# Four attention layers on one core: a shorter first load, filler matmuls in prologue and epilogue, and a normalisation step cut in two

## The edit

Three things. The weights and constants of the first layer (7 transfers) have a semaphore of their own, w0_dma, and are loaded first; all engines wait for these alone ahead of FIRST. The other 18 transfers and the row of ones are issued by SyncE behind its steps of FIRST, and TensorE waits for them ahead of the loop. SyncE waits for pen3_in ahead of FIRST, since the first mask shares a tile with the one that pen3 is made from. The normalisation's step LNa is cut: bn_stats and bn_aggr stay in LNa, and VectorE's wait for GpSimd and the two tensor_scalar move into a new step, LNr. The order strings are new. In the loop the string gives the same sequence as before, with each LNr directly behind its LNa, and 52 W steps as before. FIRST has 53 W steps where it had none, LAST has 43 where it had none, and some steps of both stand at other places; in LAST some LNr stand one to five steps behind their LNa.

```diff
--- before.py
+++ after.py
@@ -78,7 +78,7 @@
 
 
 def norm(s, v):
-    return [("LNa", s, v, 0), ("LNb", s, v, 0)]
+    return [("LNa", s, v, 0), ("LNr", s, v, 0), ("LNb", s, v, 0)]
 
 
 def feed(s, v):
@@ -133,25 +133,27 @@
 
 
 ORDER = (
-    "8404888588800815888481554800186800880088080888160116006202121202012212012220107222211240133303401313"
-    "3131333106387300003370773601756570177106761717707617100177001611707810017678877068777188781070171172"
-    "2202012122180201206227260282721113332613033131033033177381308330603014171610107010055008001400022202"
-    "0222012112221111102102282210131013304333313010313367331853703707603878418001701577800160878107076277"
-    "6200271821202201271716117120216828782882071221123363773073108373130131331803333037001016717071771101"
-    "1671171777"
+    "8400488858880081158884815548001868008800880808881601160062021212020122120122201072222112401333034001"
+    "3133131333106387300003370773600175657017711067617177076171001770016111707810017678877068777188781070"
+    "1711722202012122180201206227260282721113332613033131033003317738130833006030141711610110701005500800"
+    "1400022202022201211222111110210228221013101330043333130103133673318537037076038784180017011577800160"
+    "8781070762776200271821202201271716117120216828782882071221123363773073108373130013133180333303700101"
+    "671170717711011671171777"
 )
 
 
 FIRST_ORDER = (
-    "00001001011111111001111010111101101101100110011101101111111011101110111101011110101111111011111111"
+    "8800888888001081808888811018101811108811110881011118808881101810010111081111081011111880811810180111"
+    "108811110881011108188881101881811108818111188818111"
 )
 
 
 LAST_ORDER = (
-    "1454054010155400000000011111001122210120022202221210323301322213233301140333140133333051010100100510"
-    "1011110010010010001011110121122020102222021221302330122231312301033333011333303011010414111500000000"
-    "5011111002122100122212002221210233031224231133321033331103333305100114511000000001011110012112202100"
-    "22202212210323301232211323310333311303333011010010101110011"
+    "8841014058415001545800080008008880118180102181212102100222022122103233012322123133103331303103303834"
+    "0510100011014101010101811800801808810100808058101201122021188110210220222211203330322212103331130310"
+    "3031333380830101011018114148855100000080008811001121122112010022202122210333201222132133304031133301"
+    "0533333010115188811004008080088081018118801102012210221022022221120333012322113233103331310333330011"
+    "0110010011110110"
 )
 
 
@@ -182,6 +184,7 @@
                          if t.kind == "PV0" or (t.kind == "PV" and t.n % 2 == 0)}
         self.summed_no = {(t.s, t.a, t.n): no for no, t in enumerate(t for t in steps if t.kind == "C")}
         self.last_use = {(t.kind, t.s, t.a, t.n): t.u + USES[t.kind] - 1 for t in steps if t.kind in USES}
+        self.norm_no = {(t.s, t.a): t.l for t in steps if t.kind == "LNa"}
         self.pen0_no = {t.s: no for no, t in enumerate(t for t in steps if t.kind == "PEN0")}
         self.k0_no = {}
         self.kq_no = {}
@@ -382,6 +385,7 @@
         out_dma = each("out_dma", lambda seg, s: 16 * count(seg, s, "OUT"))
         primed = ctx.enter_context(nc.semaphore("primed"))
         settled = ctx.enter_context(nc.semaphore("settled"))
+        w0_dma = ctx.enter_context(nc.semaphore("w0_dma"))
         w_dma = ctx.enter_context(nc.semaphore("w_dma"))
         const_ready = ctx.enter_context(nc.semaphore("const_ready"))
         flag_step = ctx.enter_context(nc.semaphore("flag_step"))
@@ -391,11 +395,13 @@
         v_cleared = ctx.enter_context(nc.semaphore("v_cleared"))
 
         N_CONST = 15
-        weights = [(w0q, "w0q", KT), (w0k, "w0k", KT), (w0v, "w0v", KT), (w0o, "w0o", FT), (w1o, "w1o", KT),
+        weights0 = [(w0k, "w0k", KT), (w0q, "w0q", KT), (w0v, "w0v", KT), (w0o, "w0o", FT)]
+        weights = [(w1o, "w1o", KT),
                    (w2q, "w2q", KT), (w2k, "w2k", KT), (w2v, "w2v", KT),
                    (w2o, "w2o", KT), (w3q, "w3q", KT), (w3k, "w3k", KT), (w3v, "w3v", KT), (w3o, "w3o", KT),
                    (w4q, "w4q", KT), (w4k, "w4k", KT), (w4v, "w4v", KT), (w4o, "w4o", KT)]
-        N_W = 16 * (len(weights) + 2 + 3 + 3)
+        N_W0 = 16 * (len(weights0) + 3)
+        N_W = 16 * (len(weights) + 2 + 3)
         mask3 = mask0
 
         def last_unit(w, s, a):
@@ -493,24 +499,13 @@
 
         @block.sync
         def _(sp):
-            for tile, name, n in weights:
-                sp.dma_start(tile[:, :, :], t[name].rearrange("(k p) n -> p k n", p=P)).then_inc(w_dma, 16)
-            sp.dma_start(wf[:, :, :], t["w1f"]).then_inc(w_dma, 16)
-            sp.dma_start(wg[:, :, :], t["w1g"]).then_inc(w_dma, 16)
-            sp.dma_start(cols[:, :], t["cols"]).then_inc(w_dma, 16)
-            sp.dma_start(ident[:, :], t["ident"]).then_inc(w_dma, 16)
-            sp.dma_start(mask3[:, :, :], t["mask3"].rearrange("(t p) k -> p t k", p=P)).then_inc(w_dma, 16)
-            for tile, name in ((w1q, "w1q"), (w1k, "w1k"), (w1v, "w1v")):
-                sp.dma_start(tile[:, :], t[name]).then_inc(w_dma, 16)
+            sp.dma_start(mask3[:, :, :], t["mask3"].rearrange("(t p) k -> p t k", p=P)).then_inc(w0_dma, 16)
+            sp.dma_start(ident[:, :], t["ident"]).then_inc(w0_dma, 16)
+            sp.dma_start(cols[:, :], t["cols"]).then_inc(w0_dma, 16)
+            for tile, name, n in weights0:
+                sp.dma_start(tile[:, :, :], t[name].rearrange("(k p) n -> p k n", p=P)).then_inc(w0_dma, 16)
             sp.wait_ge(primed, 1)
-            sp.wait_ge(flag_step, 4)
-            sp.wait_ge(const_ready, N_CONST)
-            ones = ones_row.bitcast(F32).unsqueeze(1).to_broadcast([1, PAIRS, S])
-            for s in two:
-                for j in range(2):
-                    at = 64 * j + MAX_ROW
-                    sp.dma_start(k_wide[s][at:at + 1, :, :].bitcast(F32), ones).then_inc(ones_in, 16)
-            sp.wait_ge(ones_in, 16 * 4)
+            sp.wait_ge(pen3_in, 1)
 
             def load_first(w, s):
                 s_, _, ago = half_before(s, L0A)
@@ -574,7 +569,9 @@
                         if a == L1:
                             for j in range(2):
                                 at = 64 * j + PENALTY_ROW
-                                sp.dma_start(q_st[s][at:at + 1, :, :].bitcast(F32), ones).then_inc(q_dma[s].sem, 16)
+                                sp.dma_start(q_st[s][at:at + 1, :, :].bitcast(F32),
+                                             ones_row.bitcast(F32).unsqueeze(1).to_broadcast([1, PAIRS, S])
+                                             ).then_inc(q_dma[s].sem, 16)
                         sp.wait_ge(kq_hi[s].sem, kq_hi[s].at(w, w.seg.kq_no["Q", s, a] + 1))
                         for term, part in ((0, Q_HI), (2, Q_HI), (1, Q_LO)):
                             if part == Q_LO:
@@ -597,6 +594,19 @@
                                      ).then_inc(out_dma[s].sem, 16)
 
             steps(When(FIRST, 0, 0))
+            for tile, name, n in weights:
+                sp.dma_start(tile[:, :, :], t[name].rearrange("(k p) n -> p k n", p=P)).then_inc(w_dma, 16)
+            sp.dma_start(wf[:, :, :], t["w1f"]).then_inc(w_dma, 16)
+            sp.dma_start(wg[:, :, :], t["w1g"]).then_inc(w_dma, 16)
+            for tile, name in ((w1q, "w1q"), (w1k, "w1k"), (w1v, "w1v")):
+                sp.dma_start(tile[:, :], t[name]).then_inc(w_dma, 16)
+            sp.wait_ge(const_ready, N_CONST)
+            ones = ones_row.bitcast(F32).unsqueeze(1).to_broadcast([1, PAIRS, S])
+            for s in two:
+                for j in range(2):
+                    at = 64 * j + MAX_ROW
+                    sp.dma_start(k_wide[s][at:at + 1, :, :].bitcast(F32), ones).then_inc(ones_in, 16)
+            sp.wait_ge(ones_in, 16 * 4)
             sp.wait_ge(primed, 2)
             with sp.Fori(0, TURNS - 1) as i:
                 steps(When(BODY, i, 1))
@@ -654,7 +664,7 @@
             mm = nc.tensor.matmul
             turn = nc.tensor.transpose
             pe.wait_ge(primed, 1)
-            pe.wait_ge(w_dma, N_W)
+            pe.wait_ge(w0_dma, N_W0)
             pe.wait_ge(const_ready, N_CONST)
 
             pe.wait_ge(pen3_in, 1)
@@ -910,6 +920,7 @@
                     ins.then_inc(misc_full[b].sem, 1)
 
             steps(When(FIRST, 0, 0))
+            pe.wait_ge(w_dma, N_W)
             pe.wait_ge(primed, 2)
             with pe.Fori(0, TURNS - 1) as i:
                 steps(When(BODY, i, 1))
@@ -921,7 +932,7 @@
         def _(act):
             fn = nc.scalar.activation
             act.wait_ge(primed, 1)
-            act.wait_ge(w_dma, N_W)
+            act.wait_ge(w0_dma, N_W0)
             act.wait_ge(const_ready, N_CONST)
             act.wait_ge(flag_step, 4)
 
@@ -1042,7 +1053,7 @@
         def _(dve):
             v = nc.vector
             dve.wait_ge(primed, 1)
-            dve.wait_ge(w_dma, N_W)
+            dve.wait_ge(w0_dma, N_W0)
```

(4 more changed lines are left out.)

## The computation

```python
x = L0(x, ctx)      # 16 heads of 64, mask, softmax; + x, layernorm
x = L1(ctx, ctx, x) # 16 heads of 16, per-head projections; + x, layernorm; relu FF 256-1024-256; layernorm
x = L2(x, ctx)      # 16 heads of 16; + x, layernorm
# L3: h = layernorm(x); x += self_attention(h, mask)
#     h = layernorm(x); x += cross_attention(h, ctx)
#     h = layernorm(x); x += relu(h @ w1 + b1) @ w2 + b2
```

## The kernel as it stood

| | |
|---|---|
| time, median of 3 runs | 7005.38 us (7003.78 to 7006.66) |
| profiled execution | 7004.05 us, span 7002.2 us, mean granted clock 0.974 |
| TensorE matmul busy | 6258.2 us (89%) |
| TensorE weight load busy (overlaps) | 4107.9 us (59%) |
| VectorE busy | 3478.7 us (50%) |
| ScalarE busy | 2969.7 us (42%) |
| GpSimd busy | 215.8 us (3%) |
| chain that ended last | PE 64%, DVE 10%, ACT 7%, issue 7%, DMA 4% |

### Its profile

One profiled execution on the slowest core, in us unless ns is written; L12 is line 12 of the kernel. 1 busy time (PEld: TensorE's weight loads), 2 busy tenths in 40 slices (PEclk: granted clock), 3 DMA queues, 4 the chain that ended last, 5 costly groups with the idle time before them and its releaser, 6 DMA issues.

```text
span 7002.2 us, 113691 instructions
## 1 busy us (share of the span) xinstructions
PE 6258.2 (89%) x41758; PEld 4107.9 (59%) x41758; DVE 3478.7 (50%) x7306; ACT 2969.7 (42%) x6465; POOL 215.8 (3%) x464
## 2 busy tenths in 40 slices
PE   5798998989989899898989989899898998989978
PEld 3555656556655566556556565565655656556555
DVE  3455554545555454554545545555454554545444
ACT  2343543444434344443444434354344443444433
POOL 0000000000000000000000000000000000000000
PEclk9899999999999999999999999999999999999989
DMA  1223223322233221332222232322332223322233
GB/s 65 39 48 52 39 34 55 53 46 44 30 70 41 46 48 38 53 41 46 49 48 46 38 55 48 51 40 33 55 53 46 44 30 70 41 46 48 41 46 40
DMA packets 292265, 325.17 MB, mean 46 GB/s; under 512 B 43312, under 2 KB 282736, under 8 KB 283504
## 3 DMA queue, kind: packets, MB, share of 16 engines
q1 hardware_dynamic: 291696, 317.53, 27.8%
HBM read 102.42 MB, written 8.39 MB: 16 GB/s over the span
## 4 chain that ended last, share of the span: by engine, by line
PE 64%; DVE 10%; ACT 7%; issue 7%; DMA 4%; SPq 3%; POOL 1%; DVEq 0%; ACTq 0%; POOLq 0%
PE misc L683 28%; PE acc L709 6%; DVE neg_max L1111 5%; PE wide L773 4%; PE wide L796 3%; PE acc L744 3%; PE misc L842 3%; PE misc L691 3%; PE wide L728 2%; ACT probs L951 2%; PE misc L819 2%; DMA q_st<-inner 2%; PE misc L868 2%; SPq L584 2%; PE misc L878 2%
## 5 line engine op out<-in xcount | busy, mean ns | idle before, releaser
L1111 DVE TENSOR_REDUCE neg_max<-wide 128x4 f32<-128x1024 f32 x1024 | 1217.3, 1221 | 465.4 <-PE wide L796 461.1
L942 ACT ACTIVATE probs<-wide 128x1024 f32<-128x1024 f32 x768 | 784.9, 1027 | 407.0 <-PE wide L773 318.8
L796 PE MATMUL wide<-k_wide,q_st 63*128 63x256 f32 x4096 | 495.4, 335 | 210.8 <-DMA k_wide<-inner 115.5
L709 PE MATMUL acc<-probs,v 128*32 128x256 f32 x8192 | 616.3, 391 | 32.1 <-ACT probs L942 25.1
L796 PEld LDWEIGHTS wide<-k_wide,q_st 63*128 63x128 f32 x4096 | 314.5, 196 | 535.3 <-issue 354.8
L951 ACT ACTIVATE probs<-wide,top 128x256 f32<-128x256 f32 x1024 | 470.8, 476 | 218.9 <-DVE top L1127 204.2
L773 PE MATMUL wide<-q_st,k_wide 64*128 64x256 f32 x4096 | 494.6, 327 | 41.5 <-ACT probs L942 13.3
L773 PEld LDWEIGHTS wide<-q_st,k_wide 64*128 64x128 f32 x4096 | 302.8, 186 | 364.6 <-issue 259.0
L683 PE MATMUL misc<-x_t,wf 128*128 128x256 f32 x2048 | 474.8, 384 | 2.6
L1127 DVE TENSOR_REDUCE top<-wide 128x2 f32<-128x512 f32 x512 | 329.4, 685 | 284.5 <-PE wide L728 284.5
L803 PE MATMUL misc<-pen,ident_b 128*128 128x512 bf16 x1560 | 437.1, 395 | 37.6 <-issue 29.2
(11 more groups left out here) (120 smaller groups left out, 9010.8 us busy)
## 6 DMA issues: line engine op xcount, KB each, us to landing
q_st<-inner SPq DMA_DIRECT2D x768, 128.0 KB
k_wide<-inner SPq DMA_DIRECT2D x768, 128.0 KB
wf<-in_w1f SPq DMA_DIRECT2D x16, 1024.0 KB, 4.8
wg<-in_w1g SPq DMA_DIRECT2D x16, 1024.0 KB, 7.4
wf<-in_w5f SPq DMA_DIRECT2D x16, 1024.0 KB, 4.8
wg<-in_w5g SPq DMA_DIRECT2D x16, 1024.0 KB, 6.9
c_t<-in_ctx_t SPq DMA_DIRECT2D x32, 256.0 KB, 2.9
x_t<-in_x_t SPq DMA_DIRECT2D x32, 256.0 KB, 3.4
```

The costliest lines, as they stand in the source:

```text
L709: ins = mm(acc[r:r + SLOT, 0:S], v16[s][:, kt, h:h + SLOT], probs[d][:, j, pp, :], start=kt == 0, stop=kt == QT - 1, skip_group_check=True)
L796: ins = mm(wide[d][:, j, qt, :], q_st[s][rr, n, qt * P:qt * P + P], k_wide[s][rr, n, :], start=a != SA and qt == 0, stop=True, skip_group_ ...
L942: ins = fn(probs[d][:, :, :, :], wide[d][:, :, :, :], ACT.Exp, scale=SCALE[a])
L1111: v.tensor_reduce(neg_max[s][:, :, PAIRS + n::H].rearrange("p t j -> p j t"), wide[d][:, :, :, :], AX_X, ALU.max, negate=True).then_inc(wi ...
```

## A guess before measuring

The prediction took the kernel to be bound by TensorE. It summed 17 us at the start and 32 us at the ends, zero for the loop, to about 49 us: 6956 us, 8 in 10 between 6925 and 6982.

## On the chip

Run time went down by 0.57%.

The changed kernel takes 6963.54 us (median of 6 runs, 6961.77 to 6971.02) against 7006.02 us (6 runs, 7000.96 to 7007.7): ratio 0.9943, 95% interval 0.993 to 0.9956. That is 42.5 us less. The profiled execution after has a span of 6961.1 us, 41.1 us less than before.

What follows compares the result with a forecast made beforehand.

Steps and rivals of the forecast that it cites:

- the two sources of the gain: Outside the loop: 17 us from the earlier first projection and 32 us from a higher clock in prologue and epilogue.
- the ends: Prologue and epilogue: a full clock returns at most 23 and 42 us; half of that ceiling counted, 32 us gained.
- the loop, priced at zero: Fifteen turns with the norm split inside: same sequence as before, VectorE still waiting for GpSimd at the same place; zero.
- The start: Up to the first projection: waiting for 4.3 MB instead of about 9.4 MB, projection near 27 us, 17 us gained.
- The rival: Loop, in the follow-ups: longer because it starts 40 us earlier against the clock's setting; padded changed kernel's loop stays 6000 to 6010 us.

## Looking back

### Why the prediction was right, and which of its terms were not

The forecast was 6956 us with a range of 6925 to 6982; the measured time is 6963.5 us. The direction, the two sources of the gain and the total held. That the total came so close is in part luck: the ends gave 14.3 us more than they were priced at, and the loop, priced at zero, took 21.4 us.

**Main cause of the outcome.** The kernel became 42.5 us faster since the start and the two ends became 62.6 us shorter in the trace, of which the loop took 21.4 us back. The start, up to the first projection, gave 16.3 us; the prologue, from there to the first normalisation, 24.2 us; the epilogue, behind the last turn's reload of wf, 22.1 us.

**The start: right.** The prediction had VectorE's first copy at 16 us, eight W steps of 4.5 us ahead of the first projection, that projection at 27 us, and 17 us gained. The trace has 15.87 us, 5.54 us, 27.97 us and 16.3 us. Its bytes were a little low: the trace of the kernel before moved 10.08 MB ahead of the first copy (9.4 were reckoned), that of the changed kernel 4.38, and by these the pace of before would have given about 14 us. The W steps were priced at the loop's mean and ran slower: the first ten stood 0.43 us apart. Without the W steps the first projection starts at 23.02 us, so the shorter load is worth 21.3 us and the W steps in front of it cost 5.0. The loads alone were not put into the kernel before; this split rests on the traces.

**The ends: right mechanism, too small.** The prediction put the W steps' gain at half of a ceiling of 65 us, 32 us, by the clock. The ends gave 46.3 us. With the W steps taken out of prologue and epilogue the clock there fell from 0.99 and 0.96 to 0.88 in each, and the two ends grew by 17.0 and 10.0 us: W steps 27.0 us, near the 32. That activity is what releases the clock is also what the Trainium skill states ("TensorE: Matmul & The Clock Gate", Part 1, What's actually happening); the windows agree for the ends, 0.83 and 0.85 before against 0.99 and 0.96 with the gaps filled. The other 19.3 us were there without the W steps, and the prediction had no term for them: the new order of the remaining steps, the later loads and the cut of the normalisation together, not separated in the prologue. In the epilogue the cut counts: with VectorE made to wait for GpSimd at once again, and TensorE's program untouched, the epilogue grew from 349.5 to 362.7 us and its clock fell from 0.96 to 0.91. VectorE waits for GpSimd 1.2 us at each normalisation before (278.6 us of idle time over 224), yet the loss does not show as longer waiting of TensorE, which idled 59.6 and 59.9 us there, but as 60 in place of 29 us at the lower clock level; how a wait of VectorE leads to it was not tried. It is one trace against one: the kernel's times, 6971.7 and 6963.5 us, differ by 8.1 us, and their intervals overlap.

**The step that failed: "I price the fifteen turns and the norm split inside them at zero."** The loop's steps are the same on every engine, in the same order. Yet 14 turns went from 5983.9 to 6005.3 us. The cause is the place of TensorE's code: the W steps of the prologue, with the waits that came in, put 214 more TensorE instructions ahead of the loop. The loop then fetches its program in 24 packets of 16 KB in each turn, not 23. Where one packet came near 46 us of a turn, one now comes near 27 us and one near 54, and the first falls on the moment at which SyncE issues the transfers of the stacked keys (the tile k_wide), for which TensorE waits. One of these issues then takes 1.5 to 2.1 us in place of 0.6, and TensorE's wait for the keys grew from 115.5 to 126.5 us over fifteen turns.

That the place is the cause is shown from both sides: 42 more unread instructions ahead of the loop, which make the shift a full 256, brought the changed kernel's loop to 5983.3 us, the wait to 115.6 us and the time to 6947.8 us; 214 unread instructions put into the kernel before, and nothing else, lengthened its loop to 5999.9 us, the wait to 126.6 us, and its time by 17.3 us to 7024.6 us. So the normalisation's cut inside the turns is worth nothing, as priced: with it and the old place of the code the loop takes what it took before, 5983.9 us. The rival, that the loop is longer because it starts 40 us earlier against the clock's changes, is out: the changed kernel with the 42 instructions starts its loop as early. What no run separates is whether the packet's moment or the one packet more does the harm, since the two came together each time; the stretched issues, and that 1.3 of the 1.5 us of a turn are lost in its first 57 us, speak for the moment.

Of the 21.4 us, the longer wait is some 11. The other 10 go with 20 us more at the lower clock level in the first 60 us of the turns (201 against 181 us); at half speed these cost 10 us if TensorE is busy all the time, by estimate. All six traces fall into the same two groups: with 23 packets in a turn 181, 184 and 181 us at the lower level, a wait of 115.5 to 115.7 us and a loop of 5983.3 to 5987.4 us; with 24 packets 201, 198 and 195 us, 126.5 to 127.3 us and 5999.6 to 6005.3 us. That the lower clock is a consequence of the longer wait fits, but is not shown. Single turns at the same place of the code differ too, by up to 4.5 us of length, and two traces with the same TensorE program by 5.7 us of loop: the place is worth 16 to 22 us.

**What the parts are worth.** The W steps are nearly neutral as they were put in: 27.0 us gained at the ends, 5.0 us paid at the start and some 18 us in the loop, through the place of the code. Without them the kernel takes 6966.4 us, with them 6963.5, no clear difference, and with them and 42 instructions of padding 6947.8.

### What to carry to other kernels

A loop whose instructions are unchanged can still change its time when code ahead of it grows: compare turn lengths of the two traces, and if every turn is slower by a little, count the instruction packets of a turn (23 and 24 here), look for a transfer issue that became longer, and try padding ahead of the loop. Here a shift of 256 instructions in all gave the old loop back; other shifts than 214 and 256 were not tried. Cut a kernel's trace at marks that both versions have (a reload per turn, a first step); a total that fits its forecast may be a gain and a loss. Filler matmuls paid where the clock was low without them (0.88 at both ends, 27.0 us gained), and a wait of another engine, split off and moved behind other work, was worth about as much in the epilogue as the filler there (13.2 us in one trace, and 10.0).

### What the runs showed of the hardware that was not expected

In all six traces, every SyncE issue of a k_wide transfer later than 230 us that took over 1.2 us (29 before, 25 after, 31 with 42 instructions of padding, 20 with 214 in the kernel before, 31 without W steps at the ends and 22 with the normalisation's wait moved back) overlaps a 16 KB packet of q8; usual is 0.60 us. Not every overlapping issue is long (29 of 74 before), and the slower loop has fewer long ones: it matters where they lie. In the two padded kernels only TensorE's program had changed, SyncE's had not. What SyncE's issue and the packet share was not tried.
- The Trainium skill ("Runtime: NRT & Kernel Launch", Instruction fetch mechanics) has code fetched in blocks of 16 KiB of 256 instructions, and says that the cost of crossing a block is mostly hidden. The packets of 16 KB and the effect of padding to 256 agree. Most of the 24 crossings of a turn may be hidden here too, but the place of the code cost 16.0 and 21.4 us in 14 turns, 1.1 to 1.5 us in each, together with the clock in the first 60 us of the turn.
- The granted clock has no record at TensorE's first matmuls (the first record is at 49.6 us before, at 26.5 after; the first projection starts at 44.27 us before, the first W matmul at 22.59 us after), and a window there reads 1.00. The durations show otherwise: the first projection's 16 matmuls took 6.32 us before, 6.31 us without the W steps, and 3.62 us behind the eight W steps. At the start the W steps take the slow matmuls upon themselves: the first ten of their 16 started 0.43 us apart, the others near 0.22, 5.54 us in all.
